# Expert steps reordered: rows turned at the head, VectorE's subtractions regrouped, ACT's first rounding ahead of its scaling

**Trace summary.** The page is one execution under the profiler, slowest core; times in us unless marked ns, Lnnn a source line. Parts: engine busy times, 40 slices in busy tenths (PEclk is TensorE's granted clock), DMA queues, the critical chain, the costliest instruction groups (busy, mean ns, idle before and its releaser), DMA issues. The chain is left out here.

```text
span 3535.1 us, 55789 instructions
## 1 busy us (share of the span) xinstructions
PE 2639.2 (75%) x15311; PEld 2236.0 (63%) x15311; DVE 2619.7 (74%) x6603; ACT 1007.9 (29%) x2073; POOL 2179.5 (62%) x2147
## 2 busy tenths in 40 slices
PE   6888466666666665899956776777677569999997
PEld 4777354444444444789945555555555369999997
DVE  6999566666666666969967777777777778888886
ACT  0021000000000002545501111111111268888886
POOL 0455577777777774345567777777777235555554
PEclk9999677788788777999978888888888789999999
DMA  3011433333333332001133333333333447777775
GB/s 98 10 43 33 121 105 106 105 105 105 105 106 105 106 105 66 1 3 37 45 99 113 111 112 113 112 112 112 111 113 112 130 145 209 214 213 210 209 213 131
DMA packets 164679, 389.01 MB, mean 110 GB/s; under 512 B 46378, under 2 KB 95602, under 8 KB 151019
## 3 DMA queue, kind: packets, MB, share of 16 engines
q0 software_dynamic: 99072, 233.49, 24.5%
q1 hardware_dynamic: 65387, 152.94, 13.3%
HBM read 343.97 MB, written 42.98 MB: 109 GB/s over the span
## 5 line engine op out<-in xcount | busy, mean ns | idle before, releaser
L1081 POOL DMA_INDIRECT g_got<-table,e_source x1568 | 1492.0, 952 | 505.9 <-issue 458.2
L1174 PE MATMUL psum<-g_got,g_route 128*128 x3328 | 1082.0, 483 | 649.5 <-DMA g_got<-table,e_source 266.0
L1174 PEld LDWEIGHTS psum<-g_got,g_route 128*128 128x128 f32 x3328 | 760.4, 239 | 892.0 <-issue 766.9
L1107 DVE TENSOR_TENSOR A<-A,psum 128x256 f32 x1664 | 698.8, 420 | 525.7 <-PE psum L1174 347.4
L1090 DVE TENSOR_SCALAR g_route<-columns,e_local,e_weight 128x128 f32<-128x128 f32 x1664 | 471.1, 362 | 17.5 <-issue 12.5
L368 POOL DMA_INDIRECT records<-rec,place x120 | 149.6, 1247 | 220.4 <-ACT rec L580 122.2
L142 PE MATMUL psum<-e_xt_hi,e_w_hi 128*128 128x256 f32 x832 | 238.9, 287 | 34.3 <-DVE e_w_lo L1973 25.8
L1582 POOL TENSOR_TENSOR f_ht_lo<-f_ht,f_ht_hi 128x512 fp32r<-128x512 f32 x100 | 133.9, 1343 | 185.7 <-ACT f_ht_hi L1531 180.2
L142 PE MATMUL psum<-e_w_hi,e_ht_hi 128*128 128x256 f32 x832 | 237.5, 285 | 3.1 <-DVE e_w_lo L1981 3.1
L1860 POOL DMA_INDIRECT out<-e_y,e_homes x104 | 198.9, 1913 | 63.4 <-POOL e_homes L1856 47.6
L144 PE MATMUL psum<-e_xt_hi,e_w_lo 128*128 128x256 f32 x832 | 233.6, 281 | 0.0
(11 more groups left out here) (420 smaller groups left out, 5147.7 us busy)
## 6 DMA issues: line engine op xcount, KB each, us to landing
e_w<-in_m_w SPq DMA_DIRECT2D x104, 1024.0 KB, 5.3
g_got<-table,e_source POOLq DMA_INDIRECT x1568, 2.8
expert_table<-g_normal SPq DMA_DIRECT2D x52, 128.0 KB
table<-xn SPq DMA_DIRECT2D x49, 128.0 KB, 1.7
X<-in_x SPq DMA_DIRECT2D x1, 6144.0 KB
table<-f_ring SPq DMA_DIRECT2D x24, 256.0 KB, 2.1
out<-X SPq DMA_DIRECT2D x1, 6144.0 KB
f_w<-in_f_w SPq DMA_DIRECT2D x2, 1024.0 KB, 6.8
```

The source lines that it names most:

```text
L1081: pool.indirect_dma_start(got[:, c % RING, :], None, rows, bass.IndirectOffsetOnAxis(ap=source[:, c:c + 1].bitcast(U32), axis=0)).then_inc ...
L1107: dve.tensor_tensor(to, to, sums_of(c), ALU.add).then_inc(added, 1)
L1174: ins = pe.matmul(sums_of(c), route[:, c % (GB + GSEM), :], row(got, at[j % GSEM]), start=True, stop=True)
```

**Starting point.**

- median of 3 runs: 3544.34 us (3541.79 to 3544.54)
- profiled execution's own time: 3536.91 us
- its span: 3535.1 us
- TensorE busy: 2639.2 us (75%)
- VectorE busy: 2619.7 us (74%)
- ACT busy: 1007.9 us (29%)
- GpSimd busy: 2179.5 us (62%)

**Task.**

```python
def _L1_ffn_ref(x, Wr, br, ln_g, ln_b, W1, b1, W2, b2):   # H = 1024, D = 256
    probs = softmax(xt @ Wr + br)
    top_p, top_idx = jax.lax.top_k(probs, 2)
    weights = top_p / top_p.sum(axis=-1, keepdims=True)
    xn = (xt - mu) * rsqrt(var + LN_EPS)
    xe = xn[None] * ln_g[:, None, :] + ln_b[:, None, :]
    h = gelu(einsum('end,edh->enh', xe, W1) + b1[:, None, :])
    y = einsum('enh,ehd->end', h, W2) + b2[:, None, :]
    out = (weights[:, :, None] * sel(y, top_idx)).sum(axis=1)
    ...
x = x + _L1_ffn_ref(layernorm(x), ...)
```

**Change tried.** TensorE's `part(2)` (the four turns of the coming rows) moves from between the hidden products and the second products to the head of a step. On VectorE the four subtractions of the second weights of tile n come first in one run, then the coming rows (`part(2)`), then the four subtractions of inner values of tile n+1 in one run; before, the first three of inner values stood interleaved with those of the second weights, ahead of the rows. On ACT the rounding of the first weights (`part(2)`) moves ahead of the scaling of made rows (`part(-1)`).

```diff
@@ TensorE
                 def work(part):
+                    if part(2):
+
+                        m, u = part(2)
+                        pe.wait_ge(rows_in[u], uses(m, u, 32) + 32)
+                        wait(pe, x_ready, m - 1)
+                        for k in range(KD):
+                            for j in range(2):
+                                ins = pe.transpose(psum[:, 7 * u, k * MT + j * P:k * MT + (j + 1) * P],
+                                                   rows[:, u, j, k * P:(k + 1) * P], ident[:])
+                        ins.then_inc(turned, 1)
                     if part(1):
 ...
                             ins.then_inc(hid, 1)
-                    if part(2):
-
-                        m, u = part(2)
-                        pe.wait_ge(rows_in[u], uses(m, u, 32) + 32)
-                        wait(pe, x_ready, m - 1)
-                        for k in range(KD):
-                            for j in range(2):
-                                ins = pe.transpose(psum[:, 7 * u, k * MT + j * P:k * MT + (j + 1) * P],
-                                                   rows[:, u, j, k * P:(k + 1) * P], ident[:])
-                        ins.then_inc(turned, 1)
                     if part(0):
@@ VectorE
                     if part(0):
-                        low_of_w2(0)
-                    for q in range(3):
-                        if part(0):
-                            low_of_w2(q + 1)
-                        if part(1):
-                            low_of_inner(q)
+                        for q in range(4):
+                            low_of_w2(q)
                     if part(2):
 ...
                     if part(1):
-                        low_of_inner(3)
+                        for q in range(4):
+                            low_of_inner(q)
                     if part(2):
@@ ACT
-                    if part(-1):
-                        m, u = part(-1)
-                        scale_rows(m, u)
                     if part(2):
                         m, u = part(2)
                         act.wait_ge(w1_in[u], uses(m, u, 16) + 16)
                         wait(act, hid, HB * (m - 1))
                         act.copy(w1_hi[:, u, :], w1[:, u, :]).then_inc(w1_hi_ready, 1)
+                    if part(-1):
+                        m, u = part(-1)
+                        scale_rows(m, u)
                     if part(1):
```

**Estimate beforehand.** TensorE was taken to set the expert stage's pace, but for its wait for the first weights' low part. Removing 25.8 us, and perhaps 2 us at the stage's start, gave 3544.3 - 27 = 3517 us, range 3510 to 3534.

**Outcome.** Run time stayed within half a per cent, down by 0.41%.

| | kernel before | changed kernel |
|---|---|---|
| median | 3540.79 us (9 runs) | 3526.13 us (9 runs, 3523.51 to 3536.61) |
| ratio | | 0.9959, 95% interval 0.9950 to 0.9968 |
| span of the profiled execution | 3535.1 us | 3521.7 us |

A forecast was written before the change was run, and what follows sets the result against it.

The forecast's parts named there:

- The wait named as the limit: Expert stage: TensorE's first hidden product waits for the low part of the first weights, 25.8 us over 49 steps; should go.
- ACT's arm: Ahead of VectorE's subtraction of the first weights: ACT's 1.90 us rounding, behind 0.90 us scaling, would start about 0.8 us sooner.
- VectorE's arm: Coming rows held VectorE ahead of its 2.29 us subtraction; turned at the head, they would be done long before.
- the slack of the gathered rows: Gather of the next rows, ahead of the turns: some 1.5 us to spare for the median despite scaling 1.9 us later.
- the unlikely way to lose: Later scaling delays adds and gather; turns wait 1 us in each of 52 steps: +25, 3570 us; slower given 0.06.
- The step without waits: Expert stage: with the 0.53 us wait gone from about 12.4 us, TensorE alone sets a step near 11.85 us.
- The sum: Whole kernel: 25.8 us of wait and perhaps 2 us at the stage's start, hence 3544.3 - 27 = 3517 us.

**Why the prediction was right in direction and too high in size.**

**Main cause.** The change took away TensorE's wait for the low part of the first weights (25.8 us before, 0.2 us after), and a new wait gave part of it back: the turns, now at the head of a step, wait for rows whose gather the change had also made later. The turns' waits rose from 7.4 us (one) to 23.5 us (36). With the rows gathered one step sooner and nothing else altered, the changed kernel took 3499.67 us, 37.7 us less than the kernel before (ratio 0.9899), where the change as made gained 14.7 us. The late rows thus cost some 22 us (23 by these times, 21 by the ratios 0.9899 and 0.9959). The same sooner gather in the kernel before gave nothing (ratio 1.0000).

**What held.** The wait named as the limit was the limit, and ACT's arm ahead of it had to shorten: with ACT's scaling put back ahead of its rounding, TensorE waited 21.1 us for that low part again and the gain shrank to 0.1% (ratio 0.9990). The subtraction starts as forecast by ACT's rounding and no longer by the coming rows: VectorE idles 58.4 us in 52 steps for it. That VectorE's arm had to shorten too was not run by itself; the trace of the kernel before speaks for it. In one step VectorE's last work ahead of the subtraction,

```profile
3248.58 0.69 DVE L1987 TENSOR_TENSOR e_ht_lo<-e_ht,e_ht_hi 128x512 fp32r<-128x512 f32 x1
```

reached up to the subtraction's start at 3249.21, and ACT's rounding had ended at 3249.18. So a sooner rounding alone would have found VectorE still busy. The measured 3526.13 us lies inside the range given, but that is partly luck, as shown below.

**The step that failed** is the slack of the gathered rows, which the prediction put at "some 1.5 us" (its numbers give about 1.7: issue at 3255.59, 1.9 later, landing 3.6 after that, rows due one step of 11.85 behind 3250.9), so that it counted the late gather as the unlikely way to lose and left it out of the sum. The path was named rightly (scaling 1.9 us later, adds and gathers behind it, rows wanted a phase earlier), but three terms had other sizes, the first two because they were taken from the kernel before as if they would stay:

- GpSimd's copy of two numbers per partition took 0.44 us there in the median; at its new time it took 1.31 us. It now falls beneath VectorE's 2.29 us subtraction: in one step VectorE's began at 3252.81 and ended at 3255.10, the copy began at 3253.84 and ended at 3255.15. Where the copy stands clear of it, it takes 0.38 us (copied ahead of the wait) or 0.18 us (ACT's order put back).
- A gather landed 3.6 us after its issue in the kernel before, where in one step the 1 MB load of the first weights was issued 2.1 us behind the second gather (3257.64 against 3255.59). It landed after 4.9 us in the changed one, where in one step that load was issued 0.94 us ahead. How much of this is the load's doing is not settled: with the load held back some 1.5 us the median was 3.1 us, but 5.9 us in a step where load and gather met, and the time was 3536.52 us (ratio 0.9992), so that the gain was gone.
- The step without waits is 11.58 us, not the 11.85 us of the prediction. From the turns at the head of one step, by way of the scaling behind them, to the turns that need the rows it is two steps, so the slack was some 0.5 us smaller to begin with (an estimate, 2 x 0.27).

Together that is 0.9 + 1.3 + 0.5 = 2.7 us against 1.5 us, so 1.2 us too late. The loop that now set the time ran 24.17 us for two steps; two steps of TensorE alone are 23.2 us, 1.0 us less. With GpSimd's copy moved ahead of its wait for the scaling, its part of the loop was 1.9 us shorter in one step, the gathers landed after 3.4 us in the median, and the kernel took 3503.05 us, ratio 0.9908.

**The second miss, the other way.** The sum took the 25.8 us of idle time, and perhaps 2 us more, as all there was to gain (27.8 us, written as 27). The rows count idle time from the modelled end of a product that lasts 0.28 us while the next one would start 0.11 us after it. In one stop of the kernel before, the last products before it were

```profile
3250.83 0.28 PE L143 MATMUL psum<-e_w_lo,e_ht_hi 128*128 128x256 f32 x1
3250.95 0.28 PE L144 MATMUL psum<-e_w_hi,e_ht_lo 128*128 128x256 f32 x1
```

and the next started at 3251.76: 0.81 us from start to start where 0.11 us is the pace, a loss of 0.70 us for an idle row of 0.54 us. If all 49 such stops are like it, they are 34 us, near the 37.7 us that were there to be had. So the forecast of 27 us undervalued the gain by some 10 us and left out a loss of some 22 us. Either miss alone would have put the time outside the range of 3510 to 3534 us: a gain of 37 us from 3544.3 us is 3507 us, and 27 us less 22 us leaves 3539 us. That the two together came to 3526.13 us is luck.

The Trainium skill, "GPSIMD Engine Reference", section "Key points", says that GpSimd shares its on-chip memory interfaces with VectorE and contends, among others, with VectorE instructions that have two inputs there. The subtraction is one, and the trace agrees: the copy ends 0.05 us after it. It is not the only case: in the kernel before, a copy that began at 3247.54 beneath a 0.43 us VectorE rounding, which has one input, took 0.44 us and ended 0.04 us after that. The Trainium skill, "Perfetto Trace Analysis", section "Identifying the Most-Contended Engine", calls the busy share of matmuls a poor measure because they are pipelined; the traces agree, since TensorE's 96% in the kernel before leaves 4% to gain, where 7% of a step was lost (12.42 against 11.58 us).

**What to carry to other kernels.**

When a consumer moves to the head of a step and something on its producer's path moves back, add up the producer's path with the durations it will have at its new time, not those of the old trace: ask what the other engines and transfers do then. Where that slack is about as small as its own uncertainty, issue the transfer a step sooner together with the reordering; here that was a few altered numbers and worth some 22 us more. And measure a stop of TensorE from start to start, or a step by the count of matrix instructions in a window; the idle rows leave some of it out.

**What the runs showed of the hardware.**

- A GpSimd copy of 128x2 integers took 0.18 us with VectorE idle, and 1.31 us in the median beneath a 2.29 us VectorE subtraction of two on-chip tensors. In ten steps of the changed kernel in a row it ended 0.04 to 0.05 us after that subtraction: it was held up until the instruction on VectorE was done.
- The landing of a 128-row gather went with the time of a 1 MB load on another queue. It took 5.0 to 6.1 us in the 16 late gathers issued within 0.15 us of the load, and 4.4 to 6.1 us in 19 of the changed kernel whose load had been issued 0.4 to 1.2 us ahead. The median was 3.3 us over the run with ACT's order put back, where in one step the load came 2.1 us behind the second gather.
- A matrix instruction counted as 0.28 us busy while its successor started 0.11 us later, so stops of under about 0.15 us leave no trace in the idle column, and each longer one loses some 0.16 us there.
